# Four graph layers on one core: the weight stage moved into layer 0, layer 3's folds and the attention factors moved to the ends of layer 0 and of the second projection

## The chip, the core and the metric

The kernel runs on one core of a Trainium2 chip. The core's engines run side by side and wait for each other by semaphores: TensorE (PE; PEld is its weight load), VectorE (DVE), ScalarE (ACT), GpSimd (POOL) and SyncE (SP), which here only issues transfers. The metric is the device time of one execution in microseconds (us); less is better.

## What is computed

The graph has 3327 nodes with 512 features each and one adjacency matrix, 0 or 1, of 3327 x 3327. Four layers follow each other, each with a residual and a layer norm:

```python
x = _layernorm(x + _L0_gnn_ref(x, adj, L0_gnn_w_self, L0_gnn_w_neigh), axis=-1)   # relu(x w_self^T + (adj x[:,0]) * rowsum(w_neigh))
x = _layernorm(x + _L1_gnn_ref(x, adj, L1_gnn_W, L1_gnn_a), axis=-1)              # attention over neighbours, 4 heads of 128, elu
x = _layernorm(x + _L2_gnn_ref(x, adj, L2_gnn_W_lin, L2_gnn_attn_w), axis=-1)     # attention, 8 heads of 64
x = _layernorm(x + _L3_gnn_ref(x, adj, ...), axis=-1)   # relu([x W_self + b_self, mean_neighbours(x) W_nb + b_nb] W_comb + b_comb)
```

Layer 3 is computed with two folded matrices, `W_self W_comb[:512]` and `W_nb W_comb[512:]`, and one folded bias. The attention score of a pair is a sum of one number of each node, `si + sj`, so the softmax needs three vectors per head that come from exponentials of these numbers: the factors `rho` (per target), `qj` and `Bj` (per source).

## The kernel before

The program is a row of blocks, and the engines meet at the end of each. Nodes are worked on in T = 26 tiles of 128.

1. `weights_block` (lines 126 to 310) prepares all matrices. TensorE turns a matrix by 16 transposes of 128x128 (`turn`) and multiplies the two folds (`fold_in`, 16 matmuls of 512 columns each); VectorE copies each bank out. Then come `x0_rows` (the first column of x, laid out as one row on every partition, from `x0col`, which is loaded by 3327 single elements), the turns of `L0_gnn_w_self` and `L2_gnn_W_lin`, the bias product, the row `nrow`, and on VectorE eight products and four sums for `w1a` (W1 times the attention vector). SP issues the loads in program order.
2. `layer0_block` (313 to 625) goes through the tiles. For each it loads 128 adjacency rows in two halves (`rows`, SP line 383), sums them against `x0row` on VectorE (line 568), converts them to bytes on ScalarE (505), turns them by a transposing transfer (390), projects x (`project0`, PE line 454), normalises, and projects the result (`project1`, lines 470 and 474). Loads, `sums`/`convert`, `project0` and `project1` run two, two, zero and one tile apart (`skewed`). `hmean` (490) closes it.
3. `pad_block`, then `attention1_block` (921): `vector_factors`, `pool_top` (a maximum over partitions on GpSimd), `scalar_exps`, `tensor_rho`, a store and a reload of `rho` by SP, `vector_scale`; then 728 steps of one VectorE weight tile `a_wgt` (973) and its matmuls (997). At its end `Projection2` turns and projects the 26 tiles for layer 2 (PE 867 and 875, VectorE 909, 892, 896, 902), with SP loading each tile's x (847).
4. `attention2_block` (1099) begins with the same chain for 8 heads (`Factors2`), then runs 416 steps (1234 and 1291). `layer3_block` (1421) follows.

The factor chain of each attention is one line of waits: maximum, all-reduce, two sums, exponentials, transposes, copy, store, reload, first weight tile.

Of the kernel before, what the change touches and what calls it, by code (L numbers as in the profile page):

```python
# [90 lines left out]
class Layer0Inputs:  # L91


    def __init__(self, nc, ctx, x, adj, w):
        def sb(name, shape, dt=F32):
            return ctx.enter_context(nc.sbuf_tensor("l0_" + name, shape, dt, side="right"))

        def sem(name):
            return ctx.enter_context(nc.semaphore("l0_" + name))
        self.x, self.adj, self.w = x, adj, w  # L100
        self.rows = [sb(f"rows{i}", [P, HALF], I32) for i in range(2)]
        self.x0row = sb("x0row", [P, NP])
        self.w0 = sb("w0", [P, K, D])
        self.w1 = sb("w1", [P, K, D])
        self.avec = sb("avec", [P, D // 2])
        self.w1a = sb("w1a", [P, K, 8])
        self.nrow = sb("nrow", [P, D])
        self.xin = [sb(f"xin{i}", [P, D]) for i in range(2)]
        self.consts_in, self.x0_in = sem("consts_in"), sem("x0_in")
        self.folds_stored = sem("folds_stored")  # L110
        self.rows_in = [sem(f"rows_in{i}") for i in range(2)]
        self.x_in = [sem(f"x_in{i}") for i in range(2)]

    def load(self, sp):

        for hf in range(2):
            width = HALF if hf == 0 else N - HALF
            sp.dma_start(self.rows[hf][:, 0:width],
                         nodes(self.adj, 0)[:, hf * HALF:hf * HALF + width]).then_inc(self.rows_in[hf], 16)
        sp.dma_start(self.xin[0][:], nodes(self.x, 0)).then_inc(self.x_in[0], 16)  # L120
        sp.dma_start(self.w1[:], self.w["L1_gnn_W"].rearrange("(k p) c -> p k c", p=P)).then_inc(self.consts_in, 16)
        sp.dma_start(self.avec[:], self.w["L1_gnn_a"].rearrange("a b -> (a b)").partition_broadcast(P)
                     ).then_inc(self.consts_in, 16)


def weights_block(nc, w, scr, ident, ones, first, done_with):

    with ExitStack() as ctx:
        def sb(name, shape, dt=F32):
            return ctx.enter_context(nc.sbuf_tensor("w_" + name, shape, dt))  # L130

        def sem(name):
            done_with.append(nc.alloc_semaphore("w_" + name))
            return done_with[-1]

        folded = ["L3_gnn_W_self", "L3_gnn_W_nb"]
        turned = ["L0_gnn_w_self", "L2_gnn_W_lin"]
        names = folded + turned
# [24 lines left out]
        n_loads = 2
        block = ctx.enter_context(nc.Block())

        @block.sync
        def _(sp):
            def rows(ap):
                return ap.rearrange("(k p) c -> p k c", p=P)
            w_comb = rows(w["L3_gnn_W_comb"])  # L170
            for i, n in enumerate(folded):
                sp.dma_start(src[n][:], rows(w[n])).then_inc(mat_in[n], 16)
                sp.dma_start(comb[:, i * K:(i + 1) * K, :], w_comb[:, i * K:(i + 1) * K, :]).then_inc(comb_in[i], 16)
            for n in turned:
# [12 lines left out]
            sp.dma_start(scr["w2t"], trans["L2_gnn_W_lin"][:]).then_inc(stored, 16)
            sp.wait_ge(bank_read, 6 * K + 1)
            sp.dma_start(scr["bias"], bias[:]).then_inc(stored, 16)

        @block.scalar
        def _(act):
            tail = (T - 1) * P
            x0_in = w["x"][0:tail, 0:1].rearrange("(t p) a -> p (t a)", p=P)
            with nc.allow_non_contiguous_dma("the first column of x, a row of it to a partition"):
                act.dma_start(x0col[:, 0:T - 1], x0_in).then_inc(x0col_in, 16)
                act.wait_ge(x0col_zero, 1)
                for lo, hi in ((0, SPLIT), (SPLIT, TAIL)):
                    act.dma_start(x0col[lo:hi, T - 1:T], w["x"][tail + lo:tail + hi, 0:1]).then_inc(x0col_in, 16)
            for c in range(NCH):  # L200
# [20 lines left out]
        def _(pe):  # L221
# [42 lines left out]
            for n in turned:  # L264
                m = turn(n, m)
# [1414 lines left out]
```

## Time and profile before

| | us |
|---|---|
| median of 3 runs (2524.95 to 2526.67) | 2525.08 |
| the profiled execution, its time | 2528.09 |
| the profiled execution, first to last instruction (span) | 2526.3 |
| TensorE busy | 2393.9 (95%) |
| VectorE busy | 1884.5 (75%) |
| weight stage, from the start to the first sum of layer 0 | 73.76 |
| layer 0, from there to the first matmul of attention 1 | 296.4 |
| end of the second projection on TensorE (1101.26) to the first matmul of attention 2 | 23.7 |

Times of the trace count from the span's start. All durations below are from the profiled execution.

### The profile page before, as it was taken

How to read it: one execution, taken by the hardware profiler on the slowest of the kernel's cores; microseconds unless marked ns; L12 is line 12 of the kernel's file. 1: busy time of each engine (PE TensorE's matmuls, PEld its weight loads, DVE VectorE, ACT ScalarE, POOL GpSimd, SP SyncE). 2: the span in 40 equal slices, each digit the busy share in tenths (PEclk: the TensorE clock that was granted, in tenths of full speed). 3: DMA queues.
4: the chain of work that ended last, by engine and by line, in shares of the span. 5: the costliest groups of instructions: out<-in, count | busy, mean ns of one | idle time of the engine just before them, and what ended most of it. 6: DMA issues, size and time to landing. Idle time of an engine off the chain costs nothing. (4 is left out here: it accounts for less than half of the span.)

```text
span 2526.3 us, 42725 instructions
## 1 busy us (share of the span) xinstructions
PE 2393.9 (95%) x18617; PEld 1498.8 (59%) x18617; DVE 1884.5 (75%) x2078; ACT 608.3 (24%) x1599; POOL 315.5 (12%) x340
## 2 busy tenths in 40 slices
PE   8599969999999999969999999999999998999998
PEld 4254549999999998423333333333333443488886
DVE  3777738899999998979999999999999821111232
ACT  0455541121222222234000000122210221233332
POOL 0000000233423444200000000011100110000000
PEclk9799989999999999989999999999999999999999
DMA  6799920011100111210000100022220252211121
GB/s 222 218 271 277 260 50 31 19 35 34 35 35 30 35 43 50 91 46 16 28 22 22 35 22 22 25 80 76 79 74 17 92 191 87 79 43 58 51 92 67
DMA packets 142809, 193.23 MB, mean 76 GB/s; under 512 B 82922, under 2 KB 84514, under 8 KB 141854
## 3 DMA queue, kind: packets, MB, share of 16 engines
q1 hardware_dynamic: 110425, 152.99, 19.6%
q10 hardware_dynamic: 28037, 23.87, 2.9%
q0 software_dynamic: 4160, 13.63, 1.6%
q8 instruction: 146, 2.39, 0.4%
q14 instruction: 41, 0.34, 0.0%
HBM read 131.52 MB, written 47.87 MB: 71 GB/s over the span
## 5 line engine op out<-in xcount | busy, mean ns | idle before, releaser
L1291 PE MATMUL a_acc<-a_wgt,hbuf 128*32 128x416 f32 x9984 | 873.9, 513 | 8.7 <-DVE a_wgt L1234 8.7
L1234 DVE SCALAR_TENSOR_TENSOR a_wgt<-a_rho_b,f_qj,adjT 128x1664 f32<-128x1664 f32 x416 | 800.4, 1944 | 39.3 <-DMA a_rho_b<-rho 4.2
L1291 PEld LDWEIGHTS a_acc<-a_wgt,hbuf 128*32 128x32 f32 x9984 | 337.5, 110 | 544.9 <-issue 544.9
L997 PE MATMUL a_acc<-hbuf,a_wgt 128*128 128x129 f32 x5408 | 618.7, 277 | 17.2 <-DVE a_wgt L973 16.8
L997 PEld LDWEIGHTS a_acc<-hbuf,a_wgt 128*128 128x128 f32 x5408 | 609.9, 193 | 26.1 <-DVE a_wgt L973 19.6
L973 DVE SCALAR_TENSOR_TENSOR a_wgt<-a_rho_b,a_qj,adjT 128x512 f32<-128x512 f32 (+1 forms) x728 | 587.1, 846 | 42.9 <-PE a_acc L997 6.4
L1550 PE MATMUL l_acc<-l_parts,l_cols 128*128 128x512 f32 x1352 | 308.5, 390 | 4.1 <-ACT l_cols L1533 2.4
L1550 PEld LDWEIGHTS l_acc<-l_parts,l_cols 128*128 128x128 f32 x1352 | 253.2, 188 | 59.7 <-issue 4.0
L1583 DVE SCALAR_TENSOR_TENSOR l_zres<-l_acc,l_rdeg,l_zres 128x512 f32<-128x512 f32 x26 | 19.5, 751 | 218.7 <-PEq L1556 207.6
L1533 ACT CAST l_cols<-adjT 128x512 fp32r<-128x512 uint8 (+1 forms) x182 | 107.3, 591 | 201.4 <-PE l_acc L1550 200.3
L1365 ACT ACTIVATE a_normed<-a_turned,a_rden 128x64 f32<-128x64 f32 x104 | 25.7, 334 | 394.5 <-DVE a_rden L1225 394.5
L470 PE MATMUL l_ph<-l_w,l_x1T 128*128 128x512 f32 x208 | 97.9, 614 | 22.1 <-ACT l_x1T L523 22.1
L1333 POOL TENSOR_TENSOR a_rstd<-a_var,a_mhalf 128x1 f32<-128x1 f32 x13 | 24.5, 1887 | 721.1 <-ACT a_var L1384 721.1
L454 PE MATMUL l_py<-l_w,l_xT 128*128 128x512 f32 x208 | 100.4, 628 | 13.9 <-ACT l_xT L516 13.9
L568 DVE SCALAR_TENSOR_TENSOR hmean<-l_rows,l_x0row 128x1664 uint8<-128x1664 int32 x52 | 98.2, 1889 | 16.8 <-DMA l_rows<-in_adj_dram 15.8
L1025 ACT COPY a_att<-a_acc 128x387 f32<-128x387 f32 (+1 forms) x48 | 16.9, 396 | 378.2 <-PE a_acc L997 378.2
L1456 PE MATMUL l_py<-l_w_nb,l_xT 128*128 128x512 f32 x208 | 92.0, 605 | 7.3 <-DMA l_xT<-x3T 7.3
L1316 PE MATMUL a_pz<-a_w_self,a_rho_b 128*128 128x512 f32 x208 | 94.1, 596 | 2.0 <-ACT a_rho_b L1397 1.8
L505 ACT ACTIVATE l_rows<-l_rows 128x1664 uint8<-128x1664 int32 x52 | 83.2, 1600 | 44.4 <-POOL l_rows L409 24.8
L875 PE MATMUL p_ph<-p_w,p_xT 128*128 128x512 f32 x208 | 93.5, 593 | 0.4 <-DVE p_xT L909 0.4
L1365 ACT ACTIVATE hbuf<-a_turned,a_rden 128x64 f32<-128x64 f32 x104 | 25.7, 335 | 235.8 <-DVE a_rden L1225 235.8
L1472 DVE TENSOR_TENSOR l_parts<-l_py,l_parts 128x512 fp32r<-128x512 f32 x26 | 18.0, 691 | 82.0 <-ACT l_parts L1465 82.0
(184 smaller groups left out, 1530.7 us busy)
## 6 DMA issues: line engine op xcount, KB each, us to landing
l_rows<-in_adj_dram SPq DMA_DIRECT2D x25, 832.0 KB
l_rows<-in_adj_dram SPq DMA_DIRECT2D x25, 831.5 KB
a_rho_b<-rho SPq DMA_DIRECT2D x16, 832.0 KB, 4.4
x<-l_x POOLq DMA_DIRECT2D x26, 256.0 KB, 6.2
a_xin<-x ACTq DMA_DIRECT2D x26, 256.0 KB, 2.7
x<-a_xin ACTq DMA_DIRECT2D x26, 256.0 KB, 2.1
p_xin<-x SPq DMA_DIRECT2D x26, 256.0 KB, 2.6
x3T<-a_rho_b SPq DMA_DIRECT2D x26, 256.0 KB, 2.1
```

The costliest lines, as they stand in the source:

```text
L454: last = nc.tensor.matmul(p_y[:], xT[:, k, :], w0[:, k, :], start=(k == 0), stop=(k == K - 1))
L470: nc.tensor.matmul(p_h[:], x1T[:, k, :], w1[:, k, :], start=(k == 0), stop=(k == K - 1))
L568: nc.vector.scalar_tensor_tensor(out=prod[:, 0:HALF], in0=rows[hf][:], scalar=1.0, in1=x0row[:, hf * HALF:(hf + 1) * HALF], op0=ALU.mult, ...
L875: last = nc.tensor.matmul(p_h[b][:], xT[b][:, k, :], self.w2[:, k, :], start=(k == 0), stop=(k == K - 1))
L973: nc.vector.scalar_tensor_tensor(out=wgt[n % W][:, 0:w], in0=rho_b[head % 2][:, 0:w], scalar=A.qj[:, j, head:head + 1], in1=adjT[:, j // 2 ...
L997: last = nc.tensor.matmul(bank[m][:, (i - i0) * (d + 1):(i - i0 + 1) * (d + 1)], wgt[n % W][:, i * P:(i + 1) * P], h[:, j, head, :], start ...
L1234: nc.vector.scalar_tensor_tensor(out=wgt[:, n % W, :], in0=rho_b[u % 2][:], scalar=F.qj[:, j, head:head + 1], in1=adjT[:, j // 2, half * F ...
L1291: last = nc.tensor.matmul(acc[u % 2][k][32 * g:32 * g + 32, :].rearrange("p (t c) -> p t c", c=32), weights[k], streams[:, :, 32 * g:32 * ...
L1316: last = nc.tensor.matmul(p_z[t % 2][:], xT[t % 2][:, k, :], w_self[:, k, :], start=(k == 0), stop=(k == K - 1))
L1456: last = nc.tensor.matmul(p_y[b][:], xT2[b][:, k, :], w_nb[:, k, :], start=(k == 0), stop=(k == K - 1))
L1533: nc.scalar.copy(cols[b][:, 0:w], adjT[:, j // 2, CW * g:CW * g + w, j % 2]).then_inc(cols_ready, 1)
L1550: last = nc.tensor.matmul(acc[gb][i][:], cols[b][:, i * P:(i + 1) * P], parts[:, bass.ds(j, 1), k, :].rearrange("p a c -> p (a c)"), start ...
```

## The change

There is no weight block any more, and no pad block. What it did is in four places now.

- At the head of `layer0_block`: only `L0_gnn_w_self`, `L0_gnn_w_neigh` and `L1_gnn_W` are loaded there. TensorE does `x0_rows`, `turn_w0`, the first tile's transposes and `project0(0)`, the row for `nrow`, and `attention_columns`, which makes `w1a` with 16 transposes and 16 small matmuls in place of VectorE's products. ScalarE copies `x0row`, `w0`, `w1T` and `w1a` out of the banks; VectorE did these copies before.
- After the last tile of layer 0: class `Fold` for the self matrix (turn, four products, bias product), between its products the factors of attention 1 (`F1`), then the turn of `L2_gnn_W_lin` (`turn_w2`) and `hmean`. The empty-row vectors, head 0's scaling and the load of the first two `rho` rows are there too.
- After the second projection, in attention 1's block: `Fold` for the neighbour matrix, between its products the factors of attention 2 (`F2`), head 0's scaling and the first `rho` load. `Fold.load` (2.25 MB and a bias column) is issued by SP ahead of tile 22's x.
- The two layer-3 bias parts are added one after the other through memory.

The core of the diff:

```diff
+class Fold:
+    def turn(self, pe):
+        pe.wait_ge(self.src_in, 16)
+        for k in range(K):
+            if k >= 2:
+                pe.wait_ge(self.turn_read, k - 1)
...
+    def product(self, pe, f):
+        if f == 0:
+            pe.wait_ge(self.comb_in, 16)
+            pe.wait_ge(self.turn_read, K)
+        if f >= 2:
+            pe.wait_ge(self.fold_read, f - 1)
...
+    def folded(self, act, f):
+        act.wait_ge(self.fold_done, f + 1)
...
+        self.nc.scalar.copy(self.stage[f % 2], self.banks[f % 2][:]).then_inc(self.fold_read, 1)
+        act.wait_ge(self.fold_read, f + 1)
+        act.dma_start(self.scr["fold"][self.half][:, f, :], self.stage[f % 2]).then_inc(self.fold_out[f % 2], 16)
...
+            sp.dma_start(wself, matrix("L0_gnn_w_self")).then_inc(wself_in, 16)
+            sp.dma_start(xin[0][:], nodes(x, 0)).then_inc(x_in[0], 16)
+            for hf in range(2):
+                width = HALF if hf == 0 else N - HALF
+                sp.dma_start(rows[hf][:, 0:width], nodes(adj, 0)[:, hf * HALF:hf * HALF + width]).then_inc(rows_in[hf], 16)
+            sp.dma_start(wneigh, matrix("L0_gnn_w_neigh")).then_inc(wneigh_in, 16)
+            sp.dma_start(w1[:], matrix("L1_gnn_W")).then_inc(w1_in, 16)
...
+            for c in range(NCH):
+                w0c = chunk_tiles(c) * P
+                act.wait_ge(x0_done, c + 1)
+                nc.scalar.copy(x0row[:, c * CW:c * CW + w0c], p_x0[c % 2][:, 0:w0c]).then_inc(x0_in, 1)
+            for k in range(K):
+                act.wait_ge(w0_done, k + 1)
+                nc.scalar.copy(w0[:, k, :], p_w[k % 2][:]).then_inc(w0_read, 1)
+            turned0(0)
+            for t in range(2):
+                for hf in range(2):
+                    convert(t, t, hf)
+                    release(t, hf)
+                if t == 0:
+                    for i in range(H):
+                        act.wait_ge(w1T_done, i + 1)
+                        nc.scalar.copy(w1T[:, i, :], p_w[i % 2][:]).then_inc(w1T_read, 1)
...
+            turned0(1)
+            root(0)
...
+            sums(0, 0, 0)
+            sums(0, 0, 1)
+            dve.wait_ge(wneigh_in, 16)
+            nc.vector.reduce_sum(nsum, wneigh, AX.X).then_inc(nsum_ready, 1)
...
+            F.turn(pe)
+            F.product(pe, 0)
+            F.product(pe, 1)
+            F1.tensor(pe, p_rho)
+            F.product(pe, 2)
+            F.product(pe, 3)
+            F.bias_product(pe)
+            turn_w2()
...
+            if t == at:
+                sp.wait_ge(self.layer1.z_ready, 2 * T)
+                sp.wait_ge(self.layer1.tile_done, T)
+                fold.load(sp)
...
+            fold.turn(pe)
+            fold.product(pe, 0)
+            fold.product(pe, 1)
+            F2.tensor(pe, acc[1][0])
+            fold.product(pe, 2)
+            fold.product(pe, 3)
+            fold.bias_product(pe)
```

The order of instructions, as the two programs issue them. First TensorE at the start of the program, before the change; `w_ps` are the two banks, `w_comb` is layer 3's combining matrix:

```order
L231 MATMUL w_ps<-ident,w_L_gnn_W_self 128x128 [waits w_L3_gnn_W_self_in,w_consts]
L231 MATMUL w_ps<-ident,w_L_gnn_W_self 128x128 x7
...
L244 MATMUL w_ps<-w_comb,w_L_gnn_W_self_t 128x512 [waits w_comb_in0,w_bank_read]
L244 MATMUL w_ps<-w_comb,w_L_gnn_W_self_t 128x512 x7
...
L244 MATMUL w_ps<-w_comb,w_L_gnn_W_nb_t 128x512 [waits w_comb_in1,w_bank_read]
L244 MATMUL w_ps<-w_comb,w_L_gnn_W_nb_t 128x512 x7
...
L257 MATMUL w_px_0<-ident,w_x0col 128x128 [waits w_x0col_in]
L257 MATMUL w_px_0<-ident,w_x0col 128x128 x3
```

The same place on TensorE in the changed program:

```order
L431 MATMUL l_px<-ident,hbuf 128x128 [waits l0_x0col_in,l0_consts]
L431 MATMUL l_px<-ident,hbuf 128x128 x3
...
L441 MATMUL l_pw<-ident,hbuf 128x128 [waits l0_wself_in]
L441 MATMUL l_pw<-ident,hbuf 128x128 x7
...
L482 MATMUL l_py<-l_w,l_xT 128x512 [waits l0_w0_read,l0_xT_ready]
...
L446 MATMUL l_prho<-hbuf,ones 128x512 [waits l0_diag_ready]
L457 MATMUL l_pw<-ident,l_w 128x128 [waits l0_w0_read,l0_w1_in]
...
L463 MATMUL l_ps<-hbuf 128x2 [waits l0_acol_in,l0_w1T_read]
L463 MATMUL l_ps<-hbuf 128x2 x15
L482 MATMUL l_py<-l_w,l_xT 128x512 [waits l0_y_read,l0_xT_ready]
```

The product with `x0col` was behind both folds and is TensorE's first instruction now; the folds have left the place.

Second, TensorE at the end of layer 0 in the changed program, from behind the last tile's small score matmuls to the first matmul of attention 1 (`l_rest` holds the fold's matrices, `f_rho` the factors):

```order
L182 MATMUL l_pw<-ident,l_rest 128x128 [waits l0_l0_src_in]
L182 MATMUL l_pw<-ident,l_rest 128x128 x7
...
L198 MATMUL l_pw<-l_rest,l_w 128x512 [waits l0_l0_turn_read,l0_l0_comb_in]
L198 MATMUL l_pw<-l_rest,l_w 128x512 x7
L131 MATMUL l_prho<-ident,f_rho 104x128 [waits f1_exps_ready]
L198 MATMUL l_pw<-l_rest,l_w 128x512 [waits l0_l0_fold_read]
...
L214 MATMUL l_pw<-l_rest,l_bcol 128x512 [waits l0_l0_fold_read,l0_l0_bias_in]
L214 MATMUL l_pw<-l_rest,l_bcol 128x512 x3
L515 MATMUL l_px<-ident,l_rest 128x128 [waits l0_w2_in]
...
L548 MATMUL l_py<-l_w,l_xsum 128x512 [waits l0_xsum_ready]
...
L1086 MATMUL a_acc_0<-hbuf,a_wgt 128x129 [waits a1_w_ready]
```

Before the change the rows there were L474 (last tile), L490 (`hmean`, now L548), L699 (now L131) and the first L997 (now L1086). Eight groups of matmuls have come between.

Third, SP at the end of the second projection in the changed program (the waits on `px_done` pace the loads; `a_att`, `a_e` and `a_bcol` are buffers of attention 1 that now take layer 3's matrices, the first bias part and the neighbour bias):

```order
L925 DMA p_xin<-x 128x512 [waits p2_px_done] x18
L925 DMA p_xin<-x 128x512 [waits p2_px_done,a1_x_out0]
L925 DMA p_xin<-x 128x512 [waits p2_px_done,a1_x_out1]
L169 DMA a_att<-in_L_gnn_W_nb_dram 128x4x512 [waits a1_z_ready,a1_tile_done,p2_px_done,a1_x_out0]
L171 DMA a_att<-in_L_gnn_W_comb_dram 128x4x512
L172 DMA a_e<-bias_all 128x512
L174 DMA a_bcol<-in_L_gnn_b_nb_dram 128x4x1
L925 DMA p_xin<-x 128x512
L925 DMA p_xin<-x 128x512 [waits p2_px_done,a1_x_out1]
```

Before, the loads of x stood alone there, with no load between them.

## Rows read from the trace of the kernel before

**Rows 1.** Busy time by stage, the two ends: engine busy (x), PEclk, DMA share, GB/s.

```profile
350.60:370.10 19.50, 3.99 (x9) 1.44 (x10) 6.25 (x15) 9.74 (x30) 0.39 (x1) 0.69 0.09 30
...
1101.30:1125.00 23.70, 0.70 (x4) 0.29 (x5) 11.67 (x19) 10.03 (x41) 0.39 (x1) 0.59 0.21 77
```

**Rows 2.** Timeline of TensorE: start, us, line, out<-in, count [idle before <-releaser].

```profile
24.78 0.60 PE L231 MATMUL w_ps<-ident,w_L_gnn_W_nb 128*128 128x128 f32 x4
...
28.60 14.00 PE L244 MATMUL w_ps<-w_comb,w_L_gnn_W_nb_t 128*128 128x512 f32 x32 [0.78 <-DVE w_L_gnn_W_nb_t L288]
42.44 6.11 PE L257 MATMUL w_px<-ident,w_x0col 128*128 128x128 f32 x52
...
85.80 6.70 PE L454 MATMUL l_py<-l_w,l_xT 128*128 128x512 f32 x8 [10.96 <-ACT l_xT L516]
...
117.63 3.68 PE L454 MATMUL l_py<-l_w,l_xT 128*128 128x512 f32 x8
...
334.49 3.68 PE L454 MATMUL l_py<-l_w,l_xT 128*128 128x512 f32 x8
```

**Rows 3.** Timeline of VectorE, end of the weight stage and first sums.

```profile
54.61 2.28 DVE L292 TENSOR_REDUCE w_nsum<-w_wneigh 128x4 f32<-128x2048 f32 x1
56.92 0.88 DVE L294 TENSOR_SCALAR w_ndiag<-ident,w_nsum 128x128 f32<-128x128 f32 x4
...
73.76 1.89 DVE L568 SCALAR_TENSOR_TENSOR hmean<-l_rows,l_x0row 128x1664 uint8<-128x1664 int32 x1 [0.70 <-POOL l_rows L409]
...
80.04 1.89 DVE L568 SCALAR_TENSOR_TENSOR hmean<-l_rows,l_x0row 128x1664 uint8<-128x1664 int32 x1 [2.15 <-DMA l_rows<-in_adj_dram]
```

**Rows 4.** Groups of ScalarE in layer 0: xcount | busy us, mean ns.

```profile
L505 ACT ACTIVATE l_rows<-l_rows 128x1664 uint8<-128x1664 int32 x52 | 83.2, 1600 | 44.4 <-POOL l_rows L409 24.8 <-DMA l_rows<-in_adj_dram 19.4
...
L516 ACT COPY l_xT<-l_px 128x512 f32<-128x512 f32 x26 | 15.2, 586 | 4.4 <-ACT l_rows L505 3.8 <-PE l_px L446 0.5
```

**Rows 5.** Timeline of SP, issue of the second tile's adjacency rows.

```profile
75.74 2.56 SPq L383 DMA_DIRECT2D l_rows<-in_adj_dram  x2
```

**Rows 6.** Transfers from 10 to 12 us: SP's queue q1, ScalarE's q10.

```profile
DMA packets 713, 0.70 MB, mean 349 GB/s; under 512 B 373, under 2 KB 373, under 8 KB 713
...
q1 hardware_dynamic: 356, 0.70, 98.0%
q10 hardware_dynamic: 357, 0.00, 12.5%
```

**Rows 7.** Timeline at the end of layer 0, TensorE and VectorE.

```profile
349.65 0.95 PE L474 MATMUL l_ps<-l_w1a,l_x1T 128*128 128x8 f32 x8
...
370.12 2.27 PE L997 MATMUL a_acc<-hbuf,a_wgt 128*128 128x129 f32 x9 [6.16 <-DVE a_wgt L973]
...
355.95 0.32 DVE L679 TENSOR_REDUCE a_smax<-scores 128x4 f32<-128x104 f32 x1
...
361.95 0.27 DVE L682 TENSOR_TENSOR scores<-scores,a_smax_all 128x104 f32<-128x104 f32 x1 [5.68 <-POOL a_smax_all L719]
...
...
369.22 2.74 DVE L973 SCALAR_TENSOR_TENSOR a_wgt<-a_rho_b,a_qj,adjT 128x512 f32<-128x512 f32 x4 [1.38 <-DMA a_rho_b<-rho]
```

**Rows 8.** Timeline at the end of the second projection, TensorE and VectorE.

```profile
1074.43 0.60 PE L867 MATMUL a_p_rho<-ident,p_xin 128*128 128x128 f32 x4
...
1082.18 0.60 PE L867 MATMUL a_p_rho<-ident,p_xin 128*128 128x128 f32 x4
...
1094.23 7.03 PE L875 MATMUL p_ph<-p_w,p_xT 128*128 128x512 f32 x16
...
1124.99 1.61 PE L1291 MATMUL a_acc<-a_wgt,hbuf 128*32 128x416 f32 x8 [8.69 <-DVE a_wgt L1234]
...
1105.81 1.22 DVE L896 TENSOR_REDUCE scores<-p_prod 128x16 f32<-128x1024 f32 x1
...
1113.77 0.38 DVE L1061 TENSOR_TENSOR scores<-scores,f_smax_all 128x208 f32<-128x208 f32 x1 [5.64 <-POOL f_smax_all L1095]
...
1122.89 37.96 DVE L1234 SCALAR_TENSOR_TENSOR a_wgt<-a_rho_b,f_qj,adjT 128x1664 f32<-128x1664 f32 x19 [4.25 <-DMA a_rho_b<-rho]
```

More of the change, by code:

```diff
@@ new lines, in layer0_block @@
+        ve, sd, rstd = sb("ve", [P, 1]), sb("sd", [P, 1]), sb("rstd", [P, 1])
+        bcol = sb("bcol", [P, K])
+        prod = hmean[:].bitcast(U8)
+        tail = hbuf[:, (T - 14) * H * (d + 1):]
+        wself, wneigh, w1T = (tiled(tail[:, i * K * D:(i + 1) * K * D]) for i in range(3))
+        ndiag = tiled(tail[:, 3 * K * D:3 * K * D + D])
+        x0col = tail[:, 3 * K * D + D:3 * K * D + D + T]
+        nsum = tail[:, 3 * K * D + D + T:3 * K * D + D + T + K]
+        acol = tail[:, 3 * K * D + D + T + K:3 * K * D + D + T + K + 2]
@@ L495, in _ @@
         def _(act):
+            last_tile = (T - 1) * P
+            with nc.allow_non_contiguous_dma("the first column of x and the attention vector, laid over partitions"):
+                act.dma_start(x0col[:, 0:T - 1],
+                              x[0:last_tile, 0:1].rearrange("(t p) a -> p (t a)", p=P)).then_inc(x0col_in, 16)
+                act.wait_ge(x0col_zero, 1)
+                for lo, hi in ((0, SPLIT), (SPLIT, TAIL)):
+                    act.dma_start(x0col[lo:hi, T - 1:T], x[last_tile + lo:last_tile + hi, 0:1]).then_inc(x0col_in, 16)
+                act.dma_start(acol, w["L1_gnn_a"].rearrange("(i p) b -> p (i b)", p=P)).then_inc(acol_in, 16)
             def convert(t, b, hf):
@@ new lines, in _ @@
+            last.then_inc(diag_ready, 1)
+            sums(1, 1, 0)
+            sums(1, 1, 1)
+            dve.wait_ge(nrow_done, 1)
+            nc.vector.tensor_copy(nrow[:], p_rho[:]).then_inc(nrow_ready, 1)
+            norm(0, 0)
+            scale(0, 0)
+            sums(2, 0, 0)
+            sums(2, 0, 1)
+            for j in range(1, T + 1):
+                body(j, j % 2)
+            dve.wait_ge(score_done, T)
+            dve.wait_ge(s_ready, T)
+            nc.vector.tensor_scalar(empty[:], degree[:], 0.0, None, ALU.is_equal)
@@ L1099, in attention2_block @@
-def attention2_block(nc, scr, ident, adjT, h, scores, padrow, w_nb, w_nb_in):
+            fold.turned(act)
+            fold.folded(act, 0)
+            F2.scalar(act)
+            for f in range(1, K):
+                fold.folded(act, f)
+def attention2_block(nc, scr, ident, adjT, h, padrow, w_nb, w_nb_in, shared, F):
     H, d = 8, 64
```

749 lines of the change are left out of this document (339 added, 410 removed).

## Prediction

> **What bounds the kernel now.** I read the busy table first: TensorE is busy 95% of the span, so a gain can only come from the few places where it waits or runs slowly. The windows by stage name them: between layer 0 and attention 1 it worked 3.99 of 19.50 us, between the second projection and attention 2 0.70 of 23.70 [rows 1]. The third place is the start. In TensorE's timeline the reader sees the two folds' products run 14.00 us for 32 matmuls, then x0's row, and the first `project0` only at 85.80; the one of tile 3 starts at 117.63, that of tile 25 at 334.49 [rows 2]. So a tile costs 216.86 / 22 = 9.86 us, and what precedes tile 3 is start-up. VectorE's timeline says why the start is late: row sum and scalings at 54 to 60 us, first sum at 73.76 [rows 3].
>
> The two ends are the same chain of waits. At the end of layer 0 the last score product starts at 349.65; the maximum follows at 355.95, the all-reduce's reader at 361.95 (5.68 us of idle), the first weight tile at 369.22, its matmul at 370.12 [rows 7]. After the second projection: last matmuls from 1094.23 (7.03 us), last score sum ends at 1107.03, all-reduce's reader 1113.77, first weight tile 1122.89, matmul 1124.99 [rows 8].
>
> **The head, -39 us.** Fold products, the turn of `L2_gnn_W_lin` and VectorE's `w1a` go; what stays is one chain, which I follow by prices of before.
>
> *x0col.* It is the first wait of TensorE now. On its queue 3327 single elements share the engines with SP's loads: in a 2 us stretch 357 packets of its queue stood against 356 of SP's, whose total was 349 GB/s [rows 6]. SP now issues 5.125 MiB (wself, x, rows, wneigh, w1, x), 5.37 MB, 15.4 us at this rate from about 3 us. About 2050 packets of those go one for one with the small ones; the rest of the small ones go alone in a microsecond or two. So x0col lands at about 21 us (18 to 23). *x0row:* 52 matmuls took 6.11 us warm [rows 2]; cold by the ratio 6.70 / 3.68 it is 11.1; I take 8.5, nearer the middle as nothing ran before. 29.5, and the last copy 0.59 [rows 4]: 30.1.
>
> *From there.* TensorE turns `w0` in 3.8 us (28.60 - 24.78 [rows 2]) to 33.3; ScalarE copies banks and xT to 33.9 and then converts both halves of tile 0. A convert is 1.60 us [rows 4]; with its waits 1.75, so 37.4, and half 0 of tile 1 can be loaded from 35.7. VectorE does two sums of 1.89 (34.5), the row sum 2.28 and four scalings 0.88 (37.7) [rows 3]. TensorE: the nrow product, as one of 512 columns, 0.9 (38.7), turn of `w1` 3.8 (42.5), 16 small products 3.8 (four took 0.95 [rows 7]), to 46.3; the copy is done at 46.5. Behind this copy, on ScalarE, stand the two converts of tile 1: 50.0, `turned0(1)` 50.6. Tile 2's rows are free from 48.3 and take 4.3 us (issue 75.74, sum at 80.04 [rows 3, 5]): 52.6, its converts end about 56 and let tile 3 go; that lands and converts to 60.8. `project1(0)` lies behind the second: turned 62.1, 3.68 + 0.95 long, 66.8. From here the loop's rhythm: `project0(2)` at 66.8, `project0(3)` one period later, 76.7. What a half clock adds behind x0row is open: from nothing, if TensorE stays warm, to 6 us, if two projections are cold (6.70 for 3.68 each [rows 2]); I take 1.8, nearer to nothing, as the turns and small products between keep it at work. 78.5 against 117.63 [rows 2]: **-39**. Tile 0's own rows are third in SP's line and there long before x0row, so the first sums wait for x0row alone.
>
> **End of layer 0, +10.8 and -2.** Behind the last tile TensorE now does the turn (3.8), four products (14.0), the rho transpose (about 0.5), the bias product (four matmuls of the same size, 3.5), the turn of `L2_gnn_W_lin` (3.0 without the 0.78 of waiting in the row) and `hmean` (3.7): 28.5 us from the end of the last score product, 350.6, to 379.1. Then the last copy 0.6, the block's end about 0.5 (nothing in before shows it after this code; bounds 0.3 and 1.5). First weight tile 380.0 against 369.22: **+10.8**. The factors hide in it: the maximum can start at 351.2 rather than 355.95, as `hmean` no longer stands before it; all-reduce 5.7, exponentials after `folded(0)`, near 360.5; at 361.5 the second product ends and the transpose follows. Store and reload end at about 367, behind products 2 and 3. If that cover were gone the chain would end at 367 + 1.4. VectorE's Bj product also lies behind them. The fold's 2.25 MiB are issued once the last sums and converts are through, which run two tiles ahead of `project0`, and take the 7 us that two periods have. TensorE hardly stops now, so the clock, 0.69 over the old stretch [rows 1], should be up when attention 1 begins, where it was low for a while. What that is worth lies between nothing (if VectorE's weights pace the first steps anyway) and 6 us (0.31 x 19.50, were all of it repaid behind the stretch): **-2** taken, nearer nothing, since the first matmuls in [rows 7] stand 9 to a weight and wait for VectorE.
>
> **End of the second projection, +9.** `Fold.load` puts 2.25 MiB and a bias part ahead of tile 22's x in SP's line. It leaves when tile 20's transposes end, 1074.43 + 0.60 [rows 8], and at 349 GB/s takes 7.5 us before x can land, 2 us more: 1084.7. Tile 22's transposes stood at 1082.18 [rows 8], so TensorE waits 2.5 us (bounds 1, if tile 22's packets overtake, and 4). It ends at 1103.8: turn 3.8 and products 0 and 1 (7.0) to 1114.6. VectorE's last scores end at 1109.5, the maximum follows, its all-reduce 5.64 [rows 8], exponentials 1117, transposes 1118.2. So TensorE stands 3 us for them. Products 2 and 3 to 1125.1, bias 3.5 to 1128.6; the sum 0.7, its store 2 us, block end: first weight tile at 1131.9 against 1122.89: **+9.0**. The rho chain, 9.1 us from the all-reduce to the weight tile before, is through by then. TensorE again idles before attention 2, so no clock is given back: 0. The bounds are 6 (the store of the bias is waited for, but costs 1) and 13.
>
> **Sum.** -39 + 10.8 - 2 + 9.0 = -21.2. The profiled execution has 2528.09; its runs have a median 3.0 lower. 2506.9 and 2504.
>
> **The page that speaks against it.** TensorE slows around its pauses: the granted clock is 0.59 over the gap before attention 2 (half of full speed being 1.2 GHz), and `project0(0)` takes 6.70 instead of 3.68 after 10.96 us of idle [rows 1, 2]. The Trainium skill, "TensorE: Matmul & The Clock Gate", Part 1 The HAM clock gate, says that throttled is where the engine starts, and that activity releases it. By that rule the broken-up head, which gives up 14 us of dense products for short matmuls with waits, may stay cold throughout, and the time would be rival B's 2511 rather than 2504.
>
> **Rivals.**
> - *B, a colder head or a longer stall at tile 22.* For it: the head has a wait behind nearly each step. Against: no wait in it is as long as the 10.96 us of before. With x0row wholly cold 2.6 more, the turn of `w0` 3.1 (3.8 x 6.70 / 3.68), two cold projections 4.2 beyond the 1.8: 9.9 at most; with part of it, or 1.5 more at tile 22, 7. 2504 + 7 = 2511.
> - *C, the head overlaps better.* The small elements took 12.5% of the engines' time in 2 us for 357 [rows 6], so served ahead of the loads all 3327 would need 2.3 us and land near 7; the chain would start 14 us earlier: 2490. Against: the two queues stand one for one in [rows 6]. The Trainium skill, "DMA: Bandwidth & Descriptors", Queues, rings and completion order, has the engines go round the queues by packets of several descriptors each; by that rule small elements would go in bunches, and this is the rival that it supports; 356 to 357 speaks against it.
> - *D, transfers bound the first tiles.* Tiles 1 to 4 want 1.7 MB each, 4.9 us at 349 GB/s, beside stores and turned columns of the tiles before; if each lands 3 to 4 us late, 12 to 16 us go: 2516 to 2520. Against: a period of 9.86 us has twice that.
> - *E, the other side: x0col late.* Everything waits for it, and each microsecond costs one. Past 21 + 21 = 42 us the kernel is slower than before. Against: 3327 elements at 357 in 2 us are 18.6 us, so 23 at most unless the loads slow its queue.
> - *F, nothing gained:* the tiles' start is paced by ScalarE, which has eight copies and six converts of 1.60 in one line, and slips by 21 us: the head's 18 pay for the ends' 17.8, 2525. Against: its whole list to tile 2 is 15 us of work.
>
> **How the numbers follow.** Forecast 0.66 (2504, own range 2497 to 2511: 3 either way for x0col's landing and heat, 4 for the ends), B 0.12, C 0.10, D 0.05, F 0.04, E 0.03. The range 2493 to 2515 leaves out most of C, D, E and F. A measurement of this kernel tells 0.2%, 5 us, from no change: faster in the forecast, B, C and most of D, 0.93; same 0.03; slower 0.04.
>
> **What would show it.** In VectorE's timeline the first sum near 30 us; on TensorE `project0(3)` near 78, the first matmul of attention 1 near 342 (370.1 - 39 + 10.8), that of attention 2 near 1104; a wait of some 2.5 us ahead of tile 22's transposes and one of 3 ahead of the factors' transposes; a granted clock near 1 between layer 0 and attention 1. A first sum past 35, more than 6 us of idle at tile 22, or a period above 9.86 in layer 0 would make it wrong.

## The result and the profile after

The changed kernel takes 2501.79 us (median of 4 runs, 2501.43 to 2503.93), the kernel before in the same session 2525.88: a ratio of 0.9905, 95% interval 0.9888 to 0.9922. That is 24.1 us less; 21 were forecast, and 2501.8 stands in the range. The profiled execution has 2501.43 with a span of 2499.6; from span to span (2526.3) it is 26.7 less, mostly because the kernel before was profiled in an execution 2.2 us above its median. The table splits these 26.7 by the same marks in both traces; the forecasts in its last column sum to -21.2.

| from, to | before | after | change | forecast |
|---|---|---|---|---|
| start, `project0(3)` | 117.63 | 77.57 | -40.1 | -39 |
| to the last score product's end in layer 0 | 232.97 | 232.70 | -0.3 | 0 |
| to the first matmul of attention 1 | 19.52 | 28.37 | +8.9 | +10.8 |
| to tile 20's transposes in the second projection | 704.31 | 701.28 | -3.0 | -2 |
| to the second projection's last matmul | 26.83 | 32.58 | +5.8 | +2.5 |
| to the first matmul of attention 2 | 23.73 | 26.49 | +2.8 | +6.5 |
| to the end | 1401.31 | 1400.61 | -0.7 | 0 |

TensorE's timeline at the start of the changed kernel (against [rows 2]):

```profile
19.21 2.05 PE L431 MATMUL l_px<-ident,hbuf 128*128 128x128 f32 x8 [19.21 <-DMA hbuf<-in_x_dram]
...
31.14 3.70 PE L482 MATMUL l_py<-l_w,l_xT 128*128 128x512 f32 x8 [0.73 <-ACT l_xT L583]
...
39.85 5.73 PE L463 MATMUL l_ps<-hbuf 128*128 128x2 f32 x32 [0.67 <-ACT hbuf L633]
49.99 6.13 PE L482 MATMUL l_py<-l_w,l_xT 128*128 128x512 f32 x8 [4.41 <-ACT l_xT L583]
...
59.77 0.66 PE L472 MATMUL l_px<-ident,l_xin 128*128 128x128 f32 x4 [3.21 <-DMA l_xin<-in_x_dram]
61.96 5.27 PE L500 MATMUL l_ph<-l_w,l_x1T 128*128 128x512 f32 x8 [1.53 <-ACT l_x1T L590]
67.06 0.95 PE L506 MATMUL l_ps<-l_w1a,l_x1T 128*128 128x8 f32 x8
67.87 3.68 PE L482 MATMUL l_py<-l_w,l_xT 128*128 128x512 f32 x8
```

Nothing happens on TensorE for 19.21 us, until x0col lands; the idle of 4.41 is ScalarE's two converts, that of 3.21 the wait for tile 2's x. From 67.87 on the rhythm of the loop holds, 9.70 us a tile.

The end of layer 0, TensorE, then VectorE (against [rows 7]):

```profile
309.32 0.95 PE L506 MATMUL l_ps<-l_w1a,l_x1T 128*128 128x8 f32 x8
...
320.37 0.27 PE L131 MATMUL l_prho<-ident,f_rho 128*104 128x128 f32 x1
320.48 7.03 PE L198 MATMUL l_pw<-l_rest,l_w 128*128 128x512 f32 x16
...
333.12 3.60 PE L548 MATMUL l_py<-l_w,l_xsum 128*128 128x512 f32 x8
338.64 5.63 PE L1086 MATMUL a_acc<-hbuf,a_wgt 128*128 128x129 f32 x48 [1.93 <-DVE a_wgt L1062]
```

```profile
310.83 0.32 DVE L113 TENSOR_REDUCE f_smax<-scores 128x4 f32<-128x104 f32 x1
311.83 0.27 DVE L116 TENSOR_TENSOR scores<-scores,f_smax_all 128x104 f32<-128x104 f32 x1 [0.69 <-POOL f_smax_all L149]
```

TensorE runs through: between the last score product and attention 1 it hardly waits, and the factors' transpose is ready when its turn comes. The all-reduce's reader follows the maximum after 0.69 us, where it idled 5.68 us before.

The end of the second projection, the same way (against [rows 8]):

```profile
1039.92 0.60 PE L945 MATMUL a_p_free<-ident,p_xin 128*128 128x128 f32 x4
...
1051.79 1.11 PE L945 MATMUL a_p_free<-ident,p_xin 128*128 128x128 f32 x4 [3.96 <-DMA p_xin<-x]
1052.69 4.76 PE L953 MATMUL p_ph<-p_w,p_xT 128*128 128x512 f32 x8
...
1075.60 7.10 PE L198 MATMUL a_acc<-a_att,a_wgt 128*128 128x512 f32 x16 [0.77 <-ACT a_wgt L189]
1082.54 0.38 PE L131 MATMUL a_acc<-ident,f_rho 128*128 128x128 f32 x2
...
1098.99 5.21 PE L1323 MATMUL a_acc<-a_wgt,hbuf 128*32 128x416 f32 x36 [5.76 <-DVE a_wgt L1269]
```

```profile
1078.30 0.50 DVE L113 TENSOR_REDUCE f_smax<-scores 128x8 f32<-128x208 f32 x1
1079.38 0.38 DVE L116 TENSOR_TENSOR scores<-scores,f_smax_all 128x208 f32<-128x208 f32 x1 [0.57 <-POOL f_smax_all L149]
```

The wait of 3.96 ahead of tile 22's transposes is the fold's load; the next two rows are slower than their neighbours (1.11 for 0.60, 4.76 for 3.60). Ahead of the factors' transposes there is no wait, where 3 us were forecast. GpSimd's all-reduce there, in the kernel before and in the changed one:

```profile
1113.34 0.39 POOL L1095 PARTITION_ALL_REDUCE f_smax_all<-f_smax  x1 [74.81 <-issue]
1078.94 0.40 POOL L149 PARTITION_ALL_REDUCE f_smax_all<-f_smax  x1 [74.89 <-DVE f_smax L113]
```

The operation takes 0.4 us in both. Before, the idle time ahead of it ended with "issue", which means that GpSimd waited for nothing that the profile shows; now it waits for the maximum.

The windows of the changed kernel (PEclk, the granted clock, is the last column but two): the small products, `project0(1)`, the end of layer 0, the first 5 us of attention 1, and the stretch ahead of attention 2 (the ends against [rows 1]). The last line is the kernel before, the first 7.9 us of its attention 1:

```profile
39.80:45.60 5.80, 5.73 (x32) 5.65 (x32) 4.21 (x7) 0.00 (x0) 0.19 (x1) 0.63 0.28 59
50.00:56.50 6.50, 6.50 (x12) 2.87 (x12) 3.60 (x5) 4.21 (x5) 0.00 (x0) 0.62 1.13 296
310.27:338.64 28.37, 25.05 (x82) 12.29 (x80) 6.80 (x16) 10.76 (x23) 0.39 (x1) 1.00 0.40 141
338.64:344.00 5.36, 5.36 (x48) 5.36 (x49) 5.22 (x8) 5.36 (x19) 0.00 (x0) 1.00 0.01 3
...
1072.50:1098.99 26.49, 19.65 (x60) 9.17 (x57) 12.28 (x20) 7.46 (x19) 0.40 (x1) 0.94 0.30 101
370.12:378.00 7.88, 7.88 (x49) 7.88 (x50) 5.56 (x8) 7.88 (x28) 0.00 (x0) 0.68 0.01 2
```

The clock is whole at the start of attention 1, where it was 0.68 before, and it falls in the small products (0.63) and `project0(1)` (0.62) of the head.

### The profile page after: what moved, and what is told of

The parts are those of the page before. It is cut to its first block and busy times, and to the rows that moved or that the text cites. A ratio compares the mean times of both kernels' runs of the same rounds, so it can differ in the third digit from the quotient of the medians.

```text
span 2499.6 us, 42806 instructions
## 1 busy us (share of the span) xinstructions
PE 2396.9 (96%) x18665; PEld 1467.5 (59%) x18665; DVE 1858.4 (74%) x2043; ACT 623.8 (25%) x1628; POOL 315.2 (13%) x338
## 5 line engine op out<-in xcount | busy, mean ns | idle before, releaser
L1323 PEld LDWEIGHTS a_acc<-a_wgt,hbuf 128*32 128x32 f32 x9984 | 299.9, 110 | 579.6 <-issue 572.7
L1086 PE MATMUL a_acc<-hbuf,a_wgt 128*128 128x129 f32 x5408 | 615.7, 276 | 12.9 <-DVE a_wgt L1062 12.7
L1086 PEld LDWEIGHTS a_acc<-hbuf,a_wgt 128*128 128x128 f32 x5408 | 607.4, 192 | 22.0 <-DVE a_wgt L1062 21.5
L1062 DVE SCALAR_TENSOR_TENSOR a_wgt<-shared,f_qj,adjT 128x512 f32<-128x512 f32 (+1 forms) x728 | 586.1, 846 | 39.4 <-PE a_acc L1086 4.1
L1269 DVE SCALAR_TENSOR_TENSOR a_wgt<-shared,f_qj,adjT 128x1664 f32<-128x1664 f32 x208 | 400.2, 1945 | 17.4 <-PE a_acc L1323 1.5
L1269 DVE SCALAR_TENSOR_TENSOR a_wgt<-a_rho_b,f_qj,adjT 128x1664 f32<-128x1664 f32 x208 | 400.3, 1944 | 17.3 <-PE a_acc L1323 1.7
L1612 DVE SCALAR_TENSOR_TENSOR l_zres<-l_acc,l_rdeg,l_zres 128x512 f32<-128x512 f32 x26 | 19.5, 751 | 218.5 <-PEq L1585 206.3
L500 PEld LDWEIGHTS l_ph<-l_w,l_x1T 128*128 128x128 f32 x208 | 38.7, 196 | 67.3 <-issue 39.3
```

Source lines behind the costliest of these rows:

```text
L500: nc.tensor.matmul(p_h[:], x1T[:, k, :], w1[:, k, :], start=(k == 0), stop=(k == K - 1))
L1062: nc.vector.scalar_tensor_tensor(out=wgt[n % W][:, 0:w], in0=rho_b[head % 2][:, 0:w], scalar=F1.qj[:, j, head:head + 1], in1=adjT[:, j // ...
L1086: last = nc.tensor.matmul(bank[m][:, (i - i0) * (d + 1):(i - i0 + 1) * (d + 1)], wgt[n % W][:, i * P:(i + 1) * P], h[:, j, head, :], start ...
L1269: nc.vector.scalar_tensor_tensor(out=wgt[:, n % W, :], in0=rho_b[u % 2][:], scalar=F.qj[:, j, head:head + 1], in1=adjT[:, j // 2, half * F ...
L1323: last = nc.tensor.matmul(acc[u % 2][k][32 * g:32 * g + 32, :].rearrange("p (t c) -> p t c", c=32), weights[k], streams[:, :, 32 * g:32 * ...
```

## Experiments

The head is not the same in each execution: five kernels that share it had `project0(3)` at 77.57 (the changed one), 75.79 (e1 below), 79.87 (e4), 79.35 (f0) and 78.25 (f3). The small products go with it: in e1 they took 3.73 us at the whole clock, against 5.73 in the changed kernel, 5.83 in e4, 6.25 in f0 and 5.39 in f3. The window of e1:

```profile
39.35:43.10 3.75, 3.73 (x32) 3.64 (x32) 2.19 (x3) 0.00 (x0) 0.19 (x1) 1.00 1.15 101
```

So a stage behind the head is compared from a mark of its own, and a difference in the head itself counts only where it is clearly more than these 4 us or where a wait has gone. f0, f1 and f6 were run four times, the other kernels once.

**e1, the fold's load behind the last x.**

```diff
-            if t == at:
-                sp.wait_ge(self.layer1.z_ready, 2 * T)
-                sp.wait_ge(self.layer1.tile_done, T)
-                fold.load(sp)
             sp.dma_start(self.xin[b][:], self.x_t[t]).then_inc(self.x_in[b], 16)
+            if t == at:
+                sp.wait_ge(self.layer1.z_ready, 2 * T)
+                sp.wait_ge(self.layer1.tile_done, T)
+                fold.load(sp)
...
-            P2.sync(sp, fold, T - 4)
+            P2.sync(sp, fold, T - 1)
```

> Theory (the 2.25 MiB ahead of tile 22's x are the whole price there): with the neighbour fold's load behind the x of tile 25, the wait of 3.96 us ahead of tile 22's transposes goes, and the 1.7 us of slower matmuls behind it; the load leaves at about 1052 and lands by 1060, before the fold's turn, so nothing takes the wait's place. The first matmul of attention 2 moves from 1098.99 to about 1093.3 (-5.7), and the total by as much. Rival (the transfer has to be paid somewhere): TensorE waits 3 us or more at the fold's turn instead, and the total moves by less than 2.

2493.62 us. On TensorE, tile 22 keeps the period of 3.87, and the fold's turn starts without a wait:

```profile
1046.24 0.60 PE L945 MATMUL a_p_free<-ident,p_xin 128*128 128x128 f32 x4
...
1058.30 7.03 PE L953 MATMUL p_ph<-p_w,p_xT 128*128 128x512 f32 x16
1065.16 1.04 PE L182 MATMUL a_acc<-ident,a_att 128*128 128x128 f32 x8
...
1091.81 3.67 PE L1323 MATMUL a_acc<-a_wgt,hbuf 128*32 128x416 f32 x24 [5.76 <-DVE a_wgt L1269]
```

From the first matmul of attention 1 to that of attention 2 it is 755.21 us (1091.81 - 336.60) against 760.35: -5.1. The rest of the 7.8 is ahead of attention 1 (2.0) and behind the start of attention 2 (0.6). The wait came from the load's place in SP's line: behind the last x the same transfer delays nothing.

The stall itself varies. From tile 20's transposes to the projection's last matmul the kernel before and e1 take 26.83 us alike; the eight kernels with the load ahead of tile 22's x take 29.95 to 32.58, with a wait of 2.72 to 3.12 in seven of them and 3.96 in the changed one. So the load's place costs 3.1 to 5.8 us, and the changed kernel's trace is the dearest of the eight.

**e2, tile 1's converts ahead of the small products' copy.**

```diff
                         nc.scalar.copy(w1T[:, i, :], p_w[i % 2][:]).then_inc(w1T_read, 1)
-                    act.wait_ge(w1a_done, 1)
-                    nc.scalar.copy(w1a[:].rearrange("p k (i h) -> p k h i", h=H),
-                                   p_s[:].rearrange("p k (h i) -> p k h i", h=H)).then_inc(w1a_ready, 1)
             turned0(1)
+            act.wait_ge(w1a_done, 1)
+            nc.scalar.copy(w1a[:].rearrange("p k (i h) -> p k h i", h=H),
+                           p_s[:].rearrange("p k (h i) -> p k h i", h=H)).then_inc(w1a_ready, 1)
```

> Theory (the first tiles are paced by ScalarE's list): with tile 1's two converts and its transposed copy ahead of the copy of the 16 small products, TensorE's idle of 4.41 us ahead of project0(1) goes, tile 2's rows leave at 41.6 instead of 47.5, and project0(3) moves from 77.57 to 72 to 74; total -4 to -6. Rival (the first tiles' transfers pace them, since the DMA share stands at 1.0 to 1.2 from 50 us on): project0(1) earlier by 4, project0(3) within 1 us of 77.6.

2499.16 us. `project0(1)` starts at 45.64 without a wait, so ScalarE's list did pace it; behind it stood the x of tile 2. `project0(3)` starts at 74.53, 3.0 sooner than in the changed kernel, short of the 72 to 74 expected and only 1.3 sooner than in e1, so this run alone does not settle the edit's price; f1 below has a second comparison.

```profile
45.64 5.44 PE L482 MATMUL l_py<-l_w,l_xT 128*128 128x512 f32 x8
...
55.93 1.08 PE L472 MATMUL l_px<-ident,l_xin 128*128 128x128 f32 x4 [4.42 <-DMA l_xin<-in_x_dram]
...
74.53 3.68 PE L482 MATMUL l_py<-l_w,l_xT 128*128 128x512 f32 x8
```

**e3, SP's other loads behind x0col.**

```diff
             sp.dma_start(xin[0][:], nodes(x, 0)).then_inc(x_in[0], 16)
+            sp.wait_ge(x0col_in, 3 * 16)
```

> Theory (x0col's 3327 single elements are late because they take turns with SP's loads): with only the first matrix and the first x ahead and all else behind x0col's landing, it lands at 8 to 10 us instead of 19, the first matmul stands at 9 to 10, and project0(3) at 67 to 70 instead of 77.57; total -8 to -10. Rival (the single elements are slow by themselves, or their issue is): it lands past 15 us, the loads behind it come late, and project0(3) moves by less than 3 or gets later.

2490.13 us. The first matmul stands at 8.79 instead of 19.21, and `project0(3)` at 68.99: -8.6.

```profile
8.79 2.05 PE L432 MATMUL l_px<-ident,hbuf 128*128 128x128 f32 x8 [8.79 <-DMA hbuf<-in_x_dram]
...
68.99 3.68 PE L483 MATMUL l_py<-l_w,l_xT 128*128 128x512 f32 x8
```

The transfers by queue, in the changed kernel from 10 to 12 us, and in e3 from 3 to 9 (packets, MB, share; q1 is SP's, q10 ScalarE's):

```profile
q1 hardware_dynamic: 285, 0.74, 92.9%
q10 hardware_dynamic: 286, 0.00, 8.1%
```

```profile
q1 hardware_dynamic: 586, 1.13, 49.8%
q10 hardware_dynamic: 3627, 0.01, 34.3%
```

While both queues are full they still go one for one, as in [rows 6]: in each tenth of a microsecond of the 2 us shown for the changed kernel the two counts differ by 1 at most (from 5 to 5 up to 20 to 21). With few packets beside them the 3627 small packets, x0col's 3327 elements among them, are through in 6 us.

**e4, GpSimd's preparation back behind the maximum.**

```diff
-        dve.wait_ge(self.chain, 2)
+        dve.wait_ge(self.chain, 3)
...
         pool.wait_ge(self.smax_ready, 1)
+        self.nc.gpsimd.memset(self.smax_all[:], 0.0).then_inc(self.chain, 1)
+        pool.wait_ge(self.chain, 1)
         self.nc.gpsimd.partition_all_reduce(self.smax_all[:], self.smax[:], P,
```

> GpSimd gets one small memset, waiting for the maximum, ahead of each all-reduce, so that what the engine does ahead of that operation can't be done while it waits. Theory (before the change 5 of the 5.6 us were a preparation of GpSimd behind the block's start, which now lies under other work): the all-reduce's reader stands 5.6 us behind the maximum again instead of 0.57; at the end of the second projection TensorE waits about 3 us for the factors and the first matmul of attention 2 is 3 later; at the end of layer 0 nothing moves, since the exponentials wait for the first product's copy. Total +3. Rival (5.6 us came from the block's change itself): the reader stays within 1 us of the maximum, total unchanged.

2511.89 us. GpSimd, then TensorE at the end of the second projection:

```profile
1081.57 0.10 POOL L149 MEMSET f_smax_all<- 128x8 f32 x1 [74.09 <-DVE f_smax L113]
1087.62 0.40 POOL L151 PARTITION_ALL_REDUCE f_smax_all<-f_smax  x1 [5.95 <-issue]
```

```profile
1089.89 0.69 PE L131 MATMUL a_acc<-ident,f_rho 128*128 128x128 f32 x2 [4.48 <-ACT f_rho L143]
1090.37 9.83 PE L200 MATMUL a_acc<-a_att,a_wgt 128*128 128x512 f32 x16
```

The 6 us are back, in the profile as time in which GpSimd waits for nothing that it shows. This document calls them GpSimd's preparation; no row says what the engine does in them. TensorE waits 4.48 and then takes 9.83 for products of 7.03. From attention 1's first matmul to attention 2's it is 768.25 (1109.39 - 341.14), +7.9 where 3 was expected: the wait was longer and brought slow matmuls behind it. At the end of layer 0 it is 28.36 us instead of 28.37, as expected; the head and layer 0 together were 2.5 later.

**f0 to f6** replace the 26 transposing transfers of the adjacency by plain copies of the same bytes, so attention sees another adjacency; they are compared with f0 and with one another.

```diff
-                sp.dma_start_transpose(cols16[:, :, t * P:(t + 1) * P], rows8[b][:].bitcast(U16)).then_inc(cols_in[b], 16)
+                sp.dma_start(cols16[:, :, t * P:(t + 1) * P],
+                             rows8[b][:].bitcast(U16).rearrange("p (b c) -> p b c", c=P)).then_inc(cols_in[b], 16)
```

> The changed kernel with the 26 transposing transfers of the adjacency replaced by plain copies of the same bytes, so the later layers see another adjacency; this is the measure for the four kernels beside and behind it, which have the same replacement. All theories: the same work on every engine behind layer 0, so times as in the changed kernel from the end of layer 0 on; in the first tiles a copy may land sooner than a turn, project0(3) between 73 and 78, total 2496 to 2503.

2501.01 us (4 runs, 2500.34 to 2504.17), against 2501.79 of the changed kernel, so the replacement by itself costs nothing; `project0(3)` at 79.35, a little past what was expected. The trace is of the execution with 2504.17, 3.2 above this median.

**f2, the kernel before with GpSimd prepared early.** At the end of GpSimd's work in the two blocks:

```diff
+            nc.gpsimd.memset(spare[:], 0.0).then_inc(spare_set, 1)
+            pool.wait_ge(spare_set, 1)
+            nc.gpsimd.partition_all_reduce(spare_max[:], spare[:], P, bass.bass_isa.ReduceOp.max)
```

> The kernel before the change with copied rows, and with one all-reduce of a zeroed column at the end of GpSimd's work in layer 0 and one in attention 1, whose results nobody reads. Theory (5 us of the 5.6 are GpSimd's preparation of this operation, which it keeps until another kind of work comes): the all-reduce's reader follows the maximum by 0.6 us in both places, and the first weight tiles come 5 us sooner: 14.3 instead of 19.5 us from the last score product to the first matmul of attention 1, 18.7 instead of 23.7 from the second projection's end to that of attention 2. Rival (the preparation belongs to each block or each all-reduce): 5.6 us stay, and so do 19.5 and 23.7.

2512.97 us, 12.7 below the kernel before in the same session, which has the transposing transfers (their replacement cost nothing in f0). GpSimd:

```profile
341.57 0.10 POOL L438 MEMSET l_spare<- 128x1 f32 x1 [1.89 <-DMA x<-l_x]
347.29 0.38 POOL L440 PARTITION_ALL_REDUCE l_spare_max<-l_spare  x1 [5.61 <-issue]
353.32 0.38 POOL L724 PARTITION_ALL_REDUCE a_smax_all<-a_smax  x1 [5.66 <-DVE a_smax L684]
```

The first all-reduce has the 5.61 ahead of it; the second, in the next block, starts when its maximum is there, and so does the one of attention 2 (its reader follows the maximum after 0.54). The two gaps are 14.3 us (361.88 - 347.54) and 19.1 (1111.11 - 1092.03) instead of 19.5 and 23.7. So the preparation is kept over a block's change, and 9.8 us of the gaps of before were that alone. The other 2.9 us of the total lie elsewhere and were not taken apart.

**f3, the fold's products cut to one matmul of four.**

```diff
-        for c in range(K):
+        n = 1 if self.half == 0 else K
+        for c in range(n):
```

> On the kernel with copied rows: in layer 0's fold each product and the bias product is one matmul of 512 columns instead of four, so layer 3's self matrix and bias are others too; all waits, copies and stores stay. TensorE has 13.1 us less there. Theory (TensorE's own work sets the end of layer 0, and the factors hide in it with some 8 us to spare): TensorE waits about 2 us for the exponentials, and the first matmul of attention 1 comes 10 to 11 us sooner behind the last tile's scores, 18 instead of 28.4 us. Rival (the factors' chain, store and reload end close behind TensorE's work): 5 us or less sooner.

2492.16 us. From the last scores' end at 310.61 to 330.27 it is 19.7 us instead of 28.4: -8.7, nearer the theory than the rival but under it. TensorE waits 1.92 for the exponentials, as expected, and the clock over the stretch from 313.70 to 322.10 is 0.80, where it was whole; by the rows of the products that takes back about 2 more. TensorE's work sets this end; the factors hide.

**f4 and f5, TensorE busy while it waits for x0col.** 48 and 108 transposes of the unit matrix ahead of x0's row:

```diff
+            for i in range(108):
+                nc.tensor.transpose(p_y[:, 0:P], ident[:], ident[:])
```

> On the kernel with copied rows: 48 transposes of the unit matrix, whose results nobody reads, stand ahead of x0's row on TensorE and end at about 18, before x0col has landed. Theory (x0's row costs 8.5 us and not 6.1 because TensorE starts cold, however the granted clock reads 1.00 there): its groups of 8 take 1.06 from the first on, and the first sum of layer 0 moves from 28.3 to about 26. Rival (the first groups are slow for another reason, such as their operand): 2.05, 1.92 and 1.74 stay, and the first sum stays at 28.

> On the kernel with copied rows: as the busy start before, with 108 transposes of the unit matrix instead of 48, since 48 ended at 10.2 us and left TensorE idle for 9; at 0.13 us each the last 60 end at about 18. Theory (the first groups of x0's row are slow because TensorE was idle ahead of them): all groups of 8 take 1.06 to 1.10, the first sum of layer 0 starts at about 26 instead of 28. Rival (they are slow for another reason): 2.05 and 1.91 stay, and the first sum stays at 28.

2502.09 and 2500.63 us; the first sum stays, at 28.51 in f4 and 28.46 in f5. Both missed what they were made for: the added work ended at 10.2 and 16.0, and TensorE idled 9 and 4.3 us again. The windows of f5 tell it all the same (count of matmuls in brackets, PEclk as above):

```profile
2.00:6.00 4.00, 3.96 (x19) 3.96 (x20) 0.00 (x0) 0.00 (x0) 0.02 (x1) 1.00 0.98 295
6.00:10.00 4.00, 4.00 (x38) 4.00 (x37) 0.00 (x0) 0.00 (x0) 0.00 (x0) 1.00 1.05 390
...
16.00:20.30 4.30, 0.03 (x1) 0.00 (x0) 0.00 (x0) 1.27 (x1) 0.00 (x0) 0.94 0.58 122
20.30:23.60 3.30, 3.27 (x17) 3.27 (x18) 0.00 (x0) 0.58 (x1) 0.00 (x0) 0.56 0.00 0
```

19 transposes in the first 4 us, 38 in the next 4: another operand starts slow too, so the operand is not the reason, and after an idle of 4.3 us the row itself shows near half clock (0.56). That a busy start would help is not shown.

**f1, the three edits of e1 to e3 together; f6, tile 2 ahead of tile 3 on top.**

```diff
+                if t == 2:
+                    features(2, 0)
                 columns(t - 1, 1 - b)
...
+            turned1(0)
+            turned0(2)
+            for hf in range(2):
+                convert(3, 1, hf)
+                release(3, hf)
```

> The three edits together (fold load behind the last x, tile 1's converts and copy ahead of the small products' copy, loads behind x0col), on the kernel with copied rows. Theory (the three prices lie one behind the other and add): -5.1, -3.0 and -8.6, so 16.7 below the kernel with copied rows alone, within 3. Rival (the two edits in the head share a cover, because then the x of tile 2 is what they both wait for): -5 and -9, 14 below or less.

> On the kernel with three edits and copied rows: tile 2's x is issued ahead of tile 3's rows, and ScalarE turns tile 0's and tile 2's copies out ahead of tile 3's converts. Theory (what is left of the head waits in SP's and ScalarE's order behind tile 3's rows): project1(0) moves from 47.31 to 43, project0(2) from 53.42 to 49 or 50, total -3 to -4 against the three edits. Rival (the rows of tiles 3 and 4 pace the loop there, at 6 us a tile): project0(2) earlier, project0(3) within 1 us of 63.1, total within 1.

f1 takes 2481.61 us (2481.26 to 2483.52), ratio to the kernel before 0.9824 (0.9807 to 0.984), 19.4 below f0 where the prices sum to 16.7: they add, and nothing shows a shared cover. The head moved by 16.2 (79.35 to 63.12) where e2 and e3 gave 11.6. Part of it may be the head's own scatter (f0 has the second latest mark of the five), and part e2's edit: against e3, which lacks that edit in the head (and has the transposing transfers), `project0(3)` is 5.9 sooner (68.99 to 63.12) where e2 alone gave 3.0. The split stays open. f6 takes 2477.66 us (2476.73 to 2480.64), ratio 0.9814 (0.9797 to 0.983), 4.0 below f1: `project1(0)` moved from 47.31 to 43.06, `project0(2)` from 53.42 to 47.40, `project0(3)` from 63.12 to 59.46:

```profile
43.06 3.70 PE L504 MATMUL l_ph<-l_w,l_x1T 128*128 128x512 f32 x8 [0.79 <-ACT l_x1T L594]
46.59 0.95 PE L510 MATMUL l_ps<-l_w1a,l_x1T 128*128 128x8 f32 x8
47.40 3.68 PE L486 MATMUL l_py<-l_w,l_xT 128*128 128x512 f32 x8
```

## Why the prediction was right, and where it was off

- **The head** came out at -40.1 for -39, mostly by its own steps: x0col at 19.2 (forecast 21), x0's row about 8.5 us, the first sum at 28.3 (30.1), `project0(1)` at 49.99 (50.6), `project1(0)` at 61.96 (62.1). One term in it was too small: half clock added 1.9 to the small products (5.73 for 3.8), 2.4 to `project0(1)` and 1.6 to `project1(0)`, 5.9 for the 1.8 taken. The 2.4 cost nothing, as the wait for tile 2's x lay behind them; 3.5 stood in the chain. Against this x0col landed 1.8 sooner, and each of the two turns took 2.4 for 3.8. So part of rival B was true, and that the sum meets the forecast within 1.1 is in part luck: the mark scatters by 4 us between kernels with the same head. Where the small products kept the whole clock (e1), it came 1.8 us sooner.
- **The page on the clock.** By the Trainium skill, "TensorE: Matmul & The Clock Gate", Part 1 The HAM clock gate, TensorE is throttled until it has been active. The trace agrees in part: the granted clock is 0.63 and 0.62 in two stretches of the broken-up head. It did not stay cold throughout, as the prediction let that rule say: `project0(0)` took 3.70 at 31.14, and the 2511 of rival B did not come.
- **Rival C** fell as it was put (x0col ahead of the loads by itself): the two queues went 285 to 286. e3 shows that its price was near: 8.6 us for 10.4 us of earlier landing.
- **The page on the queues.** The Trainium skill, "DMA: Bandwidth & Descriptors", Queues, rings and completion order, would have had the single elements go several at a time. The trace differs: one for one, within 1 packet in each tenth of a microsecond.
- **End of layer 0**: +8.9 for +10.8. TensorE's list was right; the turns took 2 us less than rows of a stage that was waiting for copies. f3 shows that the factors hide there, as forecast. The -2 for a warm clock was -3.0 in the trace. The clock bears it out, 1.00 in the first 5 us of attention 1 where the first 7.9 us of before had 0.68: an estimated 2.5 us (0.32 x 7.88) if TensorE sets the pace there. No run took it apart.
- **End of the second projection**: +8.5 for +9.0 in sum, and that is luck: two errors of over 3 us cancel. The stall at tile 22 was priced at 2.5 and cost 5.75, most of it a wait of 3.96 and some 1.7 of slow matmuls behind it, for which the prediction had no term. In the seven other kernels with this load the wait was 2.72 to 3.12, so the wait was priced about right and the slow matmuls were what was missing. The step "the maximum follows, its all-reduce 5.64" failed: that row of before was not the operation's time but GpSimd's preparation behind the block's start (e4 brings it back, f2 takes it from the kernel before). In the changed kernel GpSimd has it behind it when the maximum comes, so the reader follows after 0.57, and the forecast wait of 3 us isn't there. The same step in the forecast of layer 0's end ("all-reduce 5.7") was wrong too, but cost nothing there, since the factors hide (e4: 28.36 us with it, 28.37 without).

So 9.8 of the 43.3 us in the two old gaps could have been had without moving any work, and the gaps of before overstated what the folds had to hide in. Two sums in the prediction are 0.2 off as written (379.1 + 0.6 + 0.5 is 380.2, and 1075.0 + 7.5 + 2 is 1084.5), which changes nothing here.

## What to carry to other kernels

A gap ahead of a rare operation may be the engine getting ready for it: look at where the engine stood and not only at who released it, and let it get ready while it waits. Work moved into a gap costs what it exceeds the chain by (28 us into 19.5 cost 8.9), and its loads cost by their place in the queue: behind the last four tiles' x instead of ahead of them was worth 3.1 to 5.8 us. At a program's start follow the smallest transfer: what everything waits for goes alone, ahead of the large ones.

## What the hardware showed unexpectedly

- GpSimd spent 5.6 to 6.0 us ahead of the first all-reduce after other work, and no such time ahead of the second (f2: 5.61, then none, over a block's change). What it does in this time no row shows.
- The clock fell under matmuls of 2 columns while TensorE was busy 5.73 of 5.80 us (0.63). It did not in each execution: in e1 the same matmuls had 1.00 and took 3.73, and the clock was 0.53 over the idle behind them.
- The granted clock reads 1.00 from the start although the first matmuls run at half speed (19 in 4 us, then 38, f5), so a clock of 1.00 ahead of the first change is no evidence.
